# GpSimd's normalisations subtract the mean as VectorE wrote it, and VectorE adds the second layer's epsilon

## The edit

The 16 negated copies of the mean, with their buffers and semaphores, are gone: GpSimd's normalisation reads the mean out of `mv` and subtracts it, where it added the negated copy. The epsilon of g (four of them, one for each block) is added by VectorE right after the variance and no longer by GpSimd; VectorE waits for its own variance first.

```diff
-        neg_mean = {n: sb(f"neg_mean_{n}", [P, TILES]) for n in LN}
-        negated = {n: sem(f"negated_{n}") for n in LN}
             def inverse_root(n, b):
-                if n == "g":
-                    pool.wait_ge(g_diff, nth(b, 1, 1))
-                    pool.tensor_scalar(var_eps[n][:], mean_sq[:], EPS, EPS, ALU.add, ALU.max)\
-                        .then_inc(eps_added[n], 1)
-                else:
+                if n != "g":
                     pool.wait_ge(st_ready[n], nth(b, 1, 1))
                     pool.tensor_scalar(var_eps[n][:], mv[n][:, :, 1], *VARIANCE[n], ALU.mult, ALU.add)\
                         .then_inc(eps_added[n], 1)
                 pool.wait_ge(eps_added[n], nth(b, 1, 1))
                 pool.tensor_tensor(rstd[n][:], var_eps[n][:], expo[:], ALU.pow).then_inc(rs_done[n], 1)
-                if n != "g":
-                    pool.tensor_scalar(neg_mean[n][:], mv[n][:, :, 0], -1.0, None, ALU.mult).then_inc(negated[n], 1)
-                    pool.wait_ge(negated[n], nth(b, 1, 1))
                 pool.wait_ge(rs_done[n], nth(b, 1, 1))

             def normalise(dst, src, n, done, first=0):
                 for t in range(first, TILES):
-                    last = pool.tensor_scalar(dst[:, t], src[:, t], neg_mean[n][:, t:t + 1],
-                                              rstd[n][:, t:t + 1], ALU.add, ALU.mult)
+                    last = pool.tensor_scalar(dst[:, t], src[:, t], mv[n][:, t, 0:1],
+                                              rstd[n][:, t:t + 1], ALU.subtract, ALU.mult)
                 last.then_inc(done, 1)
...
                 dve.scalar_tensor_tensor(mean_sq[:], totals_of(b, 1), 1.0 / F, mean2[:], ALU.mult, ALU.subtract)\
                     .then_inc(g_diff, 1)
+                dve.wait_ge(g_diff, nth(b, 1, 1))
+                if b > 0:
+                    dve.wait_ge(rs_done["g"], b)
+                dve.tensor_scalar(var_eps["g"][:], mean_sq[:], EPS, EPS, ALU.add, ALU.max).then_inc(eps_added["g"], 1)
```

## The computation

```python
def reference(x, ...):                       # x: (16, 1024, 256) f32
    x = x + attn(_layernorm(x), ...)
    x = x + ffn(_layernorm(x), ...)
    return x

def attn(x, ...):
    sig = sigmoid(x @ W_ret + b_ret)         # 256 -> 256
    ret = running mean over the sequence: r = 0.5 * sig_t + 0.5 * r
    h = layernorm(x + ret, ln1_scale, ln1_bias)
    f = gelu_tanh(h @ W1 + b1) @ W2 + b2     # 256 -> 1024 -> 256
    return layernorm(h + f, ln2_scale, ln2_bias)

def ffn(x, ...):
    h = gelu(x @ ternary(W_fc).T)            # 256 -> 1024
    h = layernorm(h, ln_w, ln_b)             # over the 1024
    return h @ ternary(W_proj).T             # 1024 -> 256
```

## The kernel as it stood

| what | value |
|---|---|
| three timed runs | 210.31, 232.54, 235.72 us (median 232.54) |
| the profiled execution | 210.31 us, its slowest core's span 208.6 us |
| spans of the eight cores in it | 202.9 to 208.6 us |
| granted TensorE clock of the cores | 0.977 to 0.991 |
| TensorE matmul busy | 192.7 us (92%), 1301 instructions |
| GpSimd busy | 167.6 us (80%), 203 instructions |
| VectorE busy | 160.5 us (77%), 376 instructions |
| ScalarE busy | 146.1 us (70%), 228 instructions |

### Profiler output for the unedited kernel

How to read it: one execution, slowest core, us unless ns; L and a number is a source line. 1 busy time by engine, 2 the same in 40 slices (tenths; PEclk the granted TensorE clock), 3 DMA queues, 4 the chain that set the end, 5 groups by cost and what they waited for, 6 DMA issues and landing times.

```text
span 208.6 us, 3633 instructions; the slowest of 8 cores (202.9 to 208.6 us)
## 1 busy us (share of the span) xinstructions
PE 192.7 (92%) x1301; PEld 132.1 (63%) x1301; DVE 160.5 (77%) x376; ACT 146.1 (70%) x228; POOL 167.6 (80%) x203
## 2 busy tenths in 40 slices
PE   7486999999999999999999999999999999889980
PEld 2153875577745768667865688566866685557670
DVE  1636795999799999799399574946298769788994
ACT  2245579999589856999486372855699998679910
POOL 3435396999896499998999999899979996997871
PEclk9969699999999999999999999999999999999997
DMA  5489850030000300000000000030000000300103
GB/s 116 112 206 325 258 173 0 2 102 3 0 3 0 101 0 3 2 0 0 3 0 0 3 0 0 0 104 0 2 5 2 0 0 3 101 0 3 50 33 118
DMA packets 7569, 9.54 MB, mean 46 GB/s; under 512 B 512, under 2 KB 6912, under 8 KB 7552
## 3 DMA queue, kind: packets, MB, share of 16 engines
q1 hardware_dynamic: 7408, 9.31, 14.9%
q10 hardware_dynamic: 144, 0.02, 0.1%
HBM read 7.22 MB, written 2.10 MB: 45 GB/s over the span
## 4 chain that ended last, share of the span: by engine, by line
PE 44%; DVE 12%; POOL 9%; issue 2%; ACT 1%; DVEq 0%; POOLq 0%
PE ring L1209 19%; PE acc L1209 17%; PE front L1191 2%; PE front L1306 2%; PE front L1209 2%; POOL x L382 2%; DVE g2T_lo L1024 2%; POOL h_res L468 2%; DVE work L1010 1%; DVE bn L914 1%; DVE y L999 1%; POOL h_res L466 1%; DVE ret L947 1%; POOL xhat L382 1%; POOL rstd L374 1%
## 5 line engine op out<-in xcount | busy, mean ns | idle before, releaser
L679 ACT ACTIVATE ring<-ring,b_full,w_scale 128x512 f32<-128x512 f32 x32 | 24.0, 749 | 19.7 <-PE ring L1209 19.7
L454 POOL TENSOR_TENSOR work<-work,square 128x512 f32<-128x512 f32 x26 | 32.9, 1267 | 3.3 <-ACT square L668 0.4
L1209 PE MATMUL acc<-w_hi,g1T_hi 128*128 128x256 f16 x128 | 34.9, 273 | 0.0
L1209 PE MATMUL acc<-w_lo,g1T_hi 128*128 128x256 f16 x128 | 34.9, 273 | 0.0
L1209 PE MATMUL acc<-w_hi,g1T_lo 128*128 128x256 f16 x128 | 34.9, 273 | 0.0
L1105 DVE SCALAR_TENSOR_TENSOR g1T_lo<-ring,part_inv,g1T_hi 128x512 f16<-128x512 f32 x32 | 23.4, 736 | 9.8 <-ACT g1T_hi L683 9.8
L1024 DVE SCALAR_TENSOR_TENSOR g2T_lo<-ring,gate_col,g2T_hi 128x512 f16<-128x512 f32 x32 | 23.8, 743 | 5.0 <-ACT square L668 3.1
L1209 PE MATMUL ring<-xhT_hi,w_lo 128*128 128x512 f16 x64 | 24.2, 379 | 0.0
L1209 PE MATMUL ring<-xhT_hi,w_hi 128*128 128x512 f16 x64 | 24.2, 379 | 0.0
L646 ACT ACTIVATE ring<-ring 128x512 f32<-128x512 f32 x32 | 19.1, 597 | 6.1 <-PE ring L1209 6.1
L713 ACT ACTIVATE g2T_hi<-ring,gate_col 128x512 f16<-128x512 f32 x32 | 22.0, 688 | 1.1
(11 more groups left out here) (232 smaller groups left out, 487.5 us busy)
## 6 DMA issues: line engine op xcount, KB each, us to landing
x_in<-x_dram SPq DMA_DIRECT2D x3, 512.0 KB, 4.9
out_dram<-y SPq DMA_DIRECT2D x6, 256.0 KB, 2.2
w_raw<-L_attn_W_dram SPq DMA_DIRECT2D x2, 512.0 KB, 7.9
x<-L_attn_W_dram SPq DMA_DIRECT2D x1, 1024.0 KB, 12.8
wfc_raw<-L_ffn_W_fc_dram SPq DMA_DIRECT2D x1, 1024.0 KB, 12.7
wproj_raw<-L_ffn_W_proj_dram SPq DMA_DIRECT2D x2, 512.0 KB, 10.8
rows<-rows_dram SPq DMA_DIRECT2D x1, 640.0 KB, 8.6
x_in<-x_dram SPq DMA_DIRECT2D x2, 256.0 KB, 4.1
```

What stands on the lines that cost most here:

```text
L454: pool.tensor_tensor(total, total, square[:, square_home(b, c)], ALU.add).then_inc(sq_added, 1)
L679: act.activation(g[:], g[:], ACT.Gelu_apprx_tanh, bias=b1_full[:, c:c + 1], scale=w1_scale[:, 0:1]).then_inc(gelu1, 1)
L1209: mm = pe.matmul(dst, lhsT, rhs, start=first and n == 0, stop=last and n == len(parts) - 1, **kw)
```

## Expected

TensorE, 92% busy, was taken to bound most of the span, with GpSimd on the path only at some normalised tiles. From 210.31 us, -1.0 - 0.3 + 0.6 = -0.7 us gave 209.6 us, range 208 to 235 us.

## Timing with the edit

Change in run time: +14.5%.

The kernel after takes 1.145 times the time of the kernel before (95% interval 1.137 to 1.153): 14.5% slower, some 30 us on about 210. The 12 runs of the kernel after lie between 239.64 and 247.48 us, their median is 244.81 us; the forecast was 209.6 us. Some executions are longer, with a lower TensorE clock on the cores of one die, and the ratios compare executions in the faster state alone: for the kernel after those of 239.64, 241.28 and 241.42 us.

What follows compares the result with a forecast made beforehand.

Steps and rivals of the forecast that it cites:

- The form that subtracts should take what the form that adds took, 2.16 us for four tiles.: GpSimd's tile normalisation: subtracting the mean was to take as long as adding its negated copy, 2.16 us for four tiles.
- The way to slower: GpSimd's normalisation: subtraction or mean from two-column tile costs 0.33 us more a tile, +5.2 us, 215 us; chance 0.05.
- In about four normalisations that the path waits for.: GpSimd's normalisations: about four, of four tiles each, are waited for, so 0.33 us more a tile costs +5.2 us.
- Taking them away shortens that chain by 1.0 us: Chain of waits: three of sixteen negated copies on GpSimd (0.53, 0.24, 0.24 us) stand ahead of awaited tiles; removal saves 1.0 us.
- 0.6 us back: VectorE, second layers: g's epsilon and the wait for its own result cost 0.2 us for each of three, 0.6 us.
- the forecast of -0.7 us: Whole kernel: net of all terms, -1.0 - 0.3 + 0.6 = -0.7 us, no change by the bound.
- the 0.3 us that the forecast gave to those of the setup: Setup, where the chain of waits doesn't reach: removing the negated copies there saves 0.3 us.
- The range: Whole kernel's time: 208 to 235 us; the change itself 208 to 212 us, the rest for spread between runs.

## Looking back

### Why the prediction was wrong

The kernel became 14.5% slower (ratio 1.145, 1.137 to 1.153) where no change was forecast. The main cause: GpSimd's two-operation instruction on a 128x256 f32 tile takes 1.22 us when one of its operations is a subtraction, and 0.55 us when both are of addition and multiplication. With the subtraction of the kernel after turned back to an addition, and nothing else, the time was 1.001 times that of the kernel before (0.995 to 1.006); with the subtraction alone put into the kernel before it was 1.172 times (1.157 to 1.187). The longer tiles reached the end because TensorE waited for them and then ran part of its work at the lower clock.

- **"The form that subtracts should take what the form that adds took, 2.16 us for four tiles."** This is the step that failed. Four tiles took 4.83 us. No row of the kernel before had this instruction of GpSimd with a subtraction. VectorE ran the very same subtract-and-multiply there in 0.41 us a tile (the row below, core 5), and that says nothing of GpSimd. The Trainium skill, page "GPSIMD Engine Reference", section 2.1, describes GpSimd's work on an elementwise `tensor_tensor` as an ordinary loop in microcode; times that depend on the operation would fit such a loop for this instruction too, but no run here looks inside it, and why the subtraction is slow stays open.

```profile
L934 DVE TENSOR_SCALAR xhat<-hs,mv_h,rstd_h x3: 406/406/412, 28.6 to 29.2; 128x256 f32<-128x256 f32 x3
```

- **The way to slower.** The prediction named a subtraction that costs GpSimd more, gave it 0.33 us a tile and 215 us in all, and a chance of one in twenty. The mechanism was right and both of its sizes were too small. The price came from a subtraction of two tiles with f16 output, another instruction (866 ns on the mean), less the 0.54 us of a normalised tile; the runs show 0.67 us a tile where that gave 0.33. That row was no measurement of this form, and it was reason for a higher chance than 0.05 all the same.
- **"In about four normalisations that the path waits for."** This term of the way to slower, the number of normalisations, was too small as well: even with the measured 0.67 us a tile it gives 4 x 4 x 0.67 = 10.7 us of some 30. In the kernel before GpSimd was busy 80% of the span, and 137.5 of the 155 us between 45 and 200 us: it has one long list in program order, and a tile that is late delays all behind it, until a transpose waits. With the subtraction in 27 of its 55 tiles, 27 x 0.67 = 18.1 us more work for it, the kernel took 18.5 us longer (16.3 to 20.7; two executions). The chain of waits of the kernel before held three of the copies; it doesn't say how much more work the engine can take elsewhere before others wait for it. In the kernel after TensorE waits 20.2 us for GpSimd's tiles, 3.1 us before.
- **The clock.** The prediction had no term for it. In a pause of 4.26 us TensorE's granted clock fell from 1.00 to 0.50 and stayed there for about 6 us of work. On the cores compared (spans of 236.1 and 208.6 us), 9.7 us of the 27.5 us between them are a longer busy time of the same 1301 matmuls, and 17.8 us are idle.
- **"Taking them away shortens that chain by 1.0 us" for the negated copies, and "0.6 us back" for VectorE's part, the epsilon.** With the addition kept and all else of the change in place the time was 1.001 times that before, which leaves between -1.0 and +1.3 us and fits the forecast of -0.7 us without showing it. The epsilon on VectorE alone gave +0.3 to +2.3 us (ratio 1.002 to 1.011), which includes the forecast 0.6 us; at the end of the kernel it cost 0.07 us. What the copies are worth by themselves, and the 0.3 us that the forecast gave to those of the setup, was not measured.
- **The range** of 208 to 235 us missed as well; the median was 244.81 us. Its upper part stood for the spread of the three runs of the kernel before, 210.31 to 235.72 us, and not for the subtraction, whose time the prediction had at 215 us.

### What to carry to other kernels

Take the time of an instruction from a row with the same engine, the same instruction and the same operations; on GpSimd a change of the operation alone made it 2.2 times as long, and a negated copy of about 0.3 us was cheap beside it, because it let four tiles of 0.55 us be additions. To drop the copy and keep the speed, the negated value would have to come from where it is made, which was not tried. Before adding work to an engine that is busy all through the middle of a kernel, count all its instructions of that kind and not only those in the chain of waits, since the chain shows who was last and not how much slack the others had: here more work for GpSimd made the kernel longer by nearly as much, while 6.0 us less work made it no shorter.

### What the runs showed of the hardware

- GpSimd, two scalar columns, 128x256 f32, median of each group of tiles: 552 to 556 ns with addition then multiplication or the other way round, 1214 to 1228 ns with subtraction then multiplication or the other way round. One group of four tiles (wproj_raw) is outside in every kernel with the addition there, at 634 to 756 ns, and one such group of core 1 of the kernel after at 1362 ns; why is open. The mean as one of two interleaved columns or as a contiguous copy: 553 and 554 ns with the addition, 1219 ns each with the subtraction. Both speeds occur side by side in one kernel.
- Fewer operations did not mean less time. In the kernel before GpSimd multiplied 128x256 f32 by one column with no second operation, and that took longer than an addition and a multiplication did; its operands are others too, and no experiment went after it:

```profile
L390 POOL TENSOR_SCALAR y<-w_raw,w_inv x6: 919/928/1570, 25.3 to 37.1; 128x256 f32<-128x256 f32 x6
```

- An instruction of VectorE on 128x4 that waited for VectorE's own result moved the next instruction by only 0.07 us (the centring began 0.29 us after the start of mean_sq in place of 0.22), less than its own 0.17 us.
- TensorE's granted clock fell to 0.50 in a pause of 4.26 us and stayed there for about 6 us of work; behind a pause of 1.74 us in the same execution it stayed at 1.00.
